# Four small moves in a two-layer kernel: the turn of the row maxima, the first packs, the routing logits and the experts' output buffers

## The chip, the core and the metric

One core of a Trainium2 chip runs the whole program. The metric is the device time of one execution in microseconds, as the median of several.

## The reference, cut to what matters

```python
# layer 0: x is [2, 1024, 128], 16 heads of 8
attn = softmax(causal(q_lat @ c_kv / sqrt(hs)))      # per head
x = x + attention(layernorm(x)) * silu(fp4_ffn(layernorm(x)))
# layer 1: a linear-attention transformer of 6 layers, gated by a mixture
logits = x @ gate_w                                   # [2048, 128] @ [128, 32]
topk_ids, topk_val = argmax(logits), max(logits)
routed = grouped_swiglu(sort_by_expert(x * sigmoid(topk_val)))   # 32 experts
x = x + transformer(xn) * silu(shared_swiglu(xn) + unsort(routed))
```

## The kernel before

The first stage works in eight items of four heads. Queries and keys are split in three bf16 parts, stored to DRAM and packed from there by 18 transfers an item. A first pass of 24 units per item makes scores and reduces them to row maxima on VectorE; a last piece of work called "top" turns the maxima on TensorE, VectorE splits them, and two transfers bring them into the packed queries. The second pass has 12 steps an item: scores, exponentials on ScalarE, values. The first pass of the next item is interleaved with it, in three places (sub 0, 1, 2) of every step, and two buffers p1 go round among all such pieces of work. Then a barrier, and the second stage: a transformer of 6 layers in slots, with the routing in its first slots; before the first slot TensorE makes projections, turns and the routing logits in a fixed order. At the end 48 tiles of sorted tokens go through their experts, ScalarE copies each result to one of four buffers, and SyncE stores them in pairs.

Of the kernel before, what the change touches and what calls it, by code (L numbers as in the profile page):

```python
# [10 lines left out]
ACT = mybir.ActivationFunctionType  # L11
# [88 lines left out]
PACKED = 16 * 2 * len(PAIRS)  # L100
PACK_RING = 4

def pack(sp, g, i, done):

    b, lo = i // 4, 4 * (i % 4)
    cols = slice(4 * T * (i % PACK_RING), 4 * T * (i % PACK_RING + 1))
    for r, pair in enumerate(PAIRS):
        for qk, dst in ((0, g.qpack), (1, g.kpack)):
            sp.dma_start(dst[r:KROWS:len(PAIRS), cols].rearrange("d (h t) -> d h t", t=T),
                         g.parts_dram[pair[qk], qk, D * lo:D * (lo + 4), b * T:(b + 1) * T].rearrange("(h d) t -> d h t", d=D)  # L110
                         ).then_inc(done, 16)
# [13 lines left out]
def attention_and_ffn(nc, g, new_sem, x, a, f):  # L125
# [19 lines left out]
    def units_at(G, sub):  # L145

        found = []
        for j in range(1, ITEMS):
            start, per = (0, 3) if j == 1 else (NS * (j - 1) - 3, 2)
            first_sub = 3 - per  # L150
            if start <= G < start + NU // per and sub >= first_sub:
                found.append(("max", j, (G - start) * per + sub - first_sub))
            if sub == 0 and G == start + NU // per:
                found.append(("top", j, 0))
        if sub == 0:
            found += [("wt", 0, n) for n, at in enumerate(WT_AT) if at == G]
            found += [("xt", 0, n) for n, at in enumerate(X_AT) if at + 4 == G]
            found += [("up", 0, 4 * b + k) for b, at in enumerate(UP_AT) if at == G for k in range(4)]
            found += [("turn", 0, t) for t, at in enumerate(TILE_AT) if at + 3 == G]
            found += [("down", 0, t) for t, at in enumerate(TILE_AT) if at + 4 == G]  # L160
            found += [("params", 0, 0)] if G == PARAMS_AT else []
        return found
# [71 lines left out]
    stored = [new_sem(f"parts_stored{b}") for b in range(B)]  # L234
    ones_in = new_sem("kpack_ones_in")
    packed_first = new_sem("packed_first")
    packed = new_sem("packed")

    with ExitStack() as ctx:
# [646 lines left out]
        with nc.Block() as block:  # L886
            @block.sync
            def _(sp):
                for b in range(4):
                    sp.dma_start(g.x[:, 4 * b:4 * b + 4, :], x[:, 4 * b:4 * b + 4, :]).then_inc(x_in[b], 16)  # L890
                sp.dma_start(w_gu[:, 0:4 * C].rearrange("p (g k) -> p g k", k=C), f.w_gate.rearrange("(g p) k -> p g k", p=WROWS)).then_inc(fw_in, 16)
                sp.dma_start(w_gu[:, 4 * C:8 * C].rearrange("p (g k) -> p g k", k=C), f.w_up.rearrange("(g p) k -> p g k", p=WROWS)).then_inc(fw_in, 16)
                sp.dma_start(w_dn[:, :], f.w_down).then_inc(fw_in, 16)
                sp.wait_ge(g.s_zero, 3)
                sp.dma_start(g.kpack[KROWS:SROWS, :].rearrange("p (r n) -> p r n", n=512),
                             g.ones16.unsqueeze(1).to_broadcast([3, PACK_RING * 4 * T // 512, 512])).then_inc(ones_in, 16)
                sp_stores(sp, 0)
                sp.wait_ge(stored[0], 16 * 6)
                pack(sp, g, 0, packed_first)
                pack(sp, g, 1, packed)  # L900
                sp_stores(sp, 1)
                for i in range(ITEMS):
                    sp_max(sp, i)
                    if i + 2 < ITEMS:
                        if i + 2 == 4:
                            sp.wait_ge(stored[1], 16 * 6)
                        sp.wait_ge(packed, PACKED * (i + 1))
                        after(sp, sc2_ready, i, 4 * NS, (3 - PACK_RING) * 4 * NS)
                        pack(sp, g, i + 2, packed)
                    if i == 2:  # L910
                        load_transformer_params(sp, g, f.next)
                    if i == 3:
                        clear_slots(sp, g)
                sp.wait_ge(max_row, 16 * ITEMS)

            @block.tensor
            def _(pe):
# [10 lines left out]
                pe.wait_ge(rest1, 8)  # L928
                pe.wait_ge(vkept, NQ)
                pe.wait_ge(g.s_mask, 3)  # L930
                pe.wait_ge(packed_first, PACKED)
                for u in range(NU):
                    pe_unit(pe, 0, u)
                pe_max(pe, 0)
# [50 lines left out]
            def _(pool):  # L985
# [4 lines left out]
                for v in v_now:  # L990
                    pool.memset(v[:, :, :, D:D + 1], 1.0).then_inc(v_staged, 1)
                    pool.memset(v[:, :, :, D + 1:], 0.0).then_inc(v_staged, 1)
                pool.wait_ge(vkept, NQ)
                pool_stage(pool, 0)
                for i in range(ITEMS):
# [18 lines left out]
def transformer_and_mixture(nc, g, new_sem, a):  # L1014
# [84 lines left out]
    m = Shared()  # L1099
    m.w_in = [new_sem(f"moe_w_in{i}") for i in range(RING)]  # L1100
    m.x_in = [new_sem(f"moe_x_in{i}") for i in range(4)]
    m.d_out = [new_sem(f"moe_d_out{i}") for i in range(2)]
    m.x_turned = new_sem("moe_x_turned")
    m.x_kept = new_sem("moe_x_kept")
    m.gu_ready = new_sem("moe_gu_ready")
# [28 lines left out]
    with ExitStack() as ctx:  # L1134
# [51 lines left out]
        w_now = by_parity[0].rearrange("p (s n) -> p s n", s=RING)  # L1186
        hs_t = by_parity[1][:, 0:2 * N].rearrange("p (c n) -> p c n", c=2)
        xs_buf = sum_space[:, 0:8 * C].rearrange("p (s c) -> p s c", s=8)
        d_buf = sum_space[:, 8 * C:12 * C].rearrange("p (s c) -> p s c", s=4)
        silu = sum_space[:, 12 * C:16 * C].rearrange("p (s n) -> p s n", s=2)  # L1190
        hid_t = feature_space[:, 0:4 * FI].rearrange("p (s n) -> p s n", s=4)
        xs_t = bv_now[:, 0:2 * P].rearrange("c (s n) -> c s n", s=2)
# [167 lines left out]
                last = pe.transpose(xn_banks[b][:, P * j:P * j + P], g.xn[:, 4 * b + j, :], g.ident)  # L1360
            last.then_inc(r.xn_turned, 1)

        def pe_route_gate(pe):
            pe.wait_ge(r.xn_kept, 4)
            pe.wait_ge(r.small_in, 64)
            pe.wait_ge(s.xt_ready, 3)
            for n in range(NT):
                last = pe.matmul(pb[0][:, E * n:E * n + E], xn_t[:, P * n:P * n + P], gate_w[:, :], start=True, stop=True)
            last.then_inc(r.logits_ready, 1)

        def pe_route_counts(pe):

# [6 lines left out]
        def pe_slot(pe, i1, i2, i3, i4):  # L1379
# [3 lines left out]
            for ch in range(NCH + 1):  # L1383
# [5 lines left out]
                    pe_scores(pe, *i2, ch, 1)  # L1389
                if i2 and ch > 0:  # L1390
                    pe_update(pe, *i2, ch - 1)
                if ch == 0:
                    if i2:
                        pe_den(pe, *i2)
# [139 lines left out]
        def dve_values(dve, l, k):  # L1534

            t = l * 4 + k
            if k == 0:
                dve_value_bias(dve, l)
                after(dve, s.ca_now, l, 2, 2)
                dve.wait_ge(s.zeroed, 2)  # L1540
            after(dve, s.v_proj, t, 1, 1)
# [95 lines left out]
        def dve_route_top(dve, ch):  # L1637

            wide = [P, NT, E]
            logit = pb[0][:, :].rearrange("p (n e) -> p n e", e=E)  # L1640
            if ch == 2:
                dve.wait_ge(r.logits_ready, 1)
                dve.wait_ge(r.iota_done, 4)
                dve.tensor_reduce(top[:, :], logit, X, ALU.max).then_inc(r.top_done, 1)
            if ch == 3:
                dve.wait_ge(r.top_done, 1)
                link(dve, dve.tensor_tensor(one_hot[:, :, :], logit, top[:, :].unsqueeze(2).to_broadcast(wide), ALU.is_equal))
            if ch == 4:
                link(dve, dve.tensor_tensor(one_hot[:, :, :], one_hot[:, :, :], place[:, :].unsqueeze(1).to_broadcast(wide), ALU.mult))
            if ch == 5:  # L1650
                link(dve, dve.tensor_reduce(slot_f[:, :], one_hot[:, :, :], X, ALU.max))
            if ch == 6:
                dve.tensor_tensor(one_hot[:, :, :], one_hot[:, :, :], slot_f[:, :].unsqueeze(2).to_broadcast(wide),
                                  ALU.is_equal).then_inc(r.one_hot_done, 1)

# [215 lines left out]
        def sp_keep(sp, pair):  # L1871
            sp.wait_ge(m.d_kept, 2 * pair + 2)
            two = ds_dram[2 * P * pair:2 * P * pair + 2 * P, :].rearrange("(j p) c -> p j c", p=P)
            lo_ = 2 * (pair % 2)
            sp.dma_start(two, d_buf[:, lo_:lo_ + 2, :]).then_inc(m.d_out[pair % 2], 16)

        def sp_experts(sp):

# [112 lines left out]
        def act_expert_step(act, k):  # L1991
            if k + 1 < NK:
                act_keep_x(act, k + 1)
            if 0 <= k - 3 < NK:
                act.wait_ge(m.d_ready, k - 2)
                if k - 3 >= 4:
                    act.wait_ge(m.d_out[(k - 3) // 2 % 2], 16 * ((k - 3) // 4))
                act.activation(d_buf[:, (k - 3) % 4, :], p_d[(k - 3) % 2][:, 0:C], ACT.Copy).then_inc(m.d_kept, 1)
            if k < NK:
                act.wait_ge(m.gu_ready, k + 1)  # L2000
                if k >= 2:
# [103 lines left out]
        with nc.Block() as block:  # L2105
# [16 lines left out]
            def _(pe):  # L2122
# [13 lines left out]
                pe_route_turn(pe, 3)  # L2136
                pe_values(pe, 0, 0)
                pe_first_turn(pe, 2)
                pe_route_gate(pe)
                pe_keys(pe, 0, 0)  # L2140
                pe_first_turn(pe, 3)
                slots(pe_slot, pe)

                pe_turn_x(pe, 0)
# [6 lines left out]
            def _(act):  # L2151
# [12 lines left out]
                act_xn_turned(act, 2)  # L2164
                act_xn_turned(act, 3)
                act_first_turned(act, 2)
                act_keys(act, 0, 0)
                act_first_turned(act, 3)
                slots(act_slot, act)

                act_keep_x(act, 0)
# [12 lines left out]
            @block.vector  # L2184
            def _(dve):
                mask = lambda o, i, m: dve.tensor_scalar(o, i, m, None, ALU.mult)
                dve_elu(dve, 0, 0, 0)
                dve_feature(dve, 0, 0, 0)
                dve_elu(dve, 0, 0, 1)
                dve_feature(dve, 0, 0, 1)  # L2190
                for v in DVE_VARS:
                    mask_q(dve, mask, 0, 0, v, s.qz_dve)
                dve_values(dve, 0, 0)
                dve_sum_keys(dve, 0, 0)
                dve_den(dve, 0, 0)
                slots(dve_slot, dve)
# [25 lines left out]
            def _(pool):  # L2222
# [28 lines left out]
                pool_final_rstd(pool, 3)  # L2251
                pool_final_affine(pool, 3)
                for out in m.d_out:
                    pool.wait_ge(out, 16 * (NK // 4))
                for n in range(NT):
                    pool.indirect_dma_start(out=routed[:, n, :], out_offset=None, in_=ds_dram,  # L2256
                                            in_offset=bass.IndirectOffsetOnAxis(ap=slot_of[:, n:n + 1], axis=0)).then_inc(f.gathered[n // 4], 16)
# [127 lines left out]
```

## Time and profile before

| what | value |
| --- | --- |
| time, median of 3 | 1274.24 us (1268.01 to 1276.32) |
| the profiled execution | 1273.14 us, span 1271.4 us |
| busy: PE, DVE, ACT, POOL | 1140.7, 861.6, 662.7, 359.4 us |
| granted TensorE clock 45 to 75 us, 75 to 119, 441 to 464, 464 to 500 | 0.50, 0.90, 0.72, 0.92 |
| first stage ends, first instruction after the barrier | 441.7 us |
| first item's 18 packs issued on SyncE | from 29.86 us, one every 0.70 us |
| last of the other things the first unit waits for (masks, parts, values) | 36.8 us |
| wait of TensorE for VectorE's mask (L1567) in chunks of the first slot | 0.61 to 0.73 us |
| experts, 1160 to 1244 us: PE, PEld busy, DMA share | 79.0, 73.1 us, 0.83 |
| indirect gathers on GpSimd at the end | 16, 1.25 us apart, 1243.8 to 1263.6 us |

The engines are PE (TensorE matmul), PEld (its weight loads), DVE (VectorE), ACT (ScalarE), POOL (GpSimd) and SP (SyncE); SPq is SyncE issuing transfers. A row names the line of the kernel, what is written and what is read. "idle before" is time in which the engine had nothing to run, with what ended it.

### The profile page before, as it was taken

What the parts mean: (1) busy time and instruction counts of PE and PEld (TensorE: products, weight loads), DVE (VectorE), ACT (ScalarE), POOL (GpSimd) and SP (SyncE); (2) the same over time, 40 slices, a digit from 0 to 9 for tenths busy, and PEclk for the clock granted to TensorE, in tenths of its full rate; (3) what the DMA queues carried; (4) which work ended last, traced back from release to release, by engine and by line L of the source; (5) the groups of instructions that cost most, each with busy time, mean ns of one, the idle gap of its engine ahead of it and who ended that gap; (6) DMA issues with size and microseconds to landing.
All of it is one profiled execution on the core that took longest, in us unless ns stands there. A gap on an engine that the chain in (4) does not pass through costs nothing.

```text
span 1271.4 us, 36091 instructions
## 1 busy us (share of the span) xinstructions
PE 1140.7 (90%) x14934; PEld 690.9 (54%) x14934; DVE 861.6 (68%) x2192; ACT 662.7 (52%) x1197; POOL 359.4 (28%) x346
## 2 busy tenths in 40 slices
PE   5678898889898698989999999999999999999996
PEld 3233344435343365655565666566566656658894
DVE  5668878787777437777767677777766777744534
ACT  4136675565666553555555545455565455534542
POOL 2001101111112202333333344444333334432414
PEclk9569999998989879999999999999999999989998
DMA  3311034101000000000000000000000000035782
GB/s 114 120 40 40 17 115 139 38 3 40 3 1 3 11 29 2 9 2 5 18 12 7 19 13 13 9 23 13 2 13 11 9 4 20 2 118 165 243 265 75
DMA packets 53121, 56.73 MB, mean 45 GB/s; under 512 B 6017, under 2 KB 40029, under 8 KB 52957
## 3 DMA queue, kind: packets, MB, share of 16 engines
q1 hardware_dynamic: 51197, 52.08, 13.6%
q8 instruction: 119, 1.95, 0.6%
q0 software_dynamic: 1024, 2.10, 0.6%
q14 instruction: 45, 0.37, 0.1%
q10 hardware_dynamic: 736, 0.23, 0.1%
HBM read 42.56 MB, written 11.73 MB: 43 GB/s over the span
## 4 chain that ended last, share of the span: by engine, by line
PE 46%; DVE 9%; issue 4%; POOL 2%; DMA 2%; ACT 1%; SPq 1%; POOLq 0%; DVEq 0%; ACTq 0%
PE lt_pa L1256 9%; PE lt_pb L1326 7%; PE lt_pb L1335 7%; PE lt_pn L1276 4%; PE lt_pn L1272 3%; PE lt_pj L1240 2%; PE lt_pj L1910 2%; DVE lt_a_m L1567 2%; PE lt_pst L1294 2%; PE lt_pj L1220 2%; PE lt_pb L1316 2%; DMA moe_sorted_out<-lt_sum_space 2%; PE lt_pj L1233 2%; DVE lt_xh L1628 1%; POOL lt_xs L2256 1%
## 5 line engine op out<-in xcount | busy, mean ns | idle before, releaser
L637 ACT ACTIVATE probs<-p 128x512 f32<-128x512 f32 (+3 forms) x384 | 178.9, 491 | 148.6 <-PE p L544 116.9
L662 DVE TENSOR_REDUCE rowmax<-p 128x2 f32<-128x256 f32 (+5 forms) x192 | 177.1, 953 | 68.5 <-PE p L528 67.7
L1567 DVE TENSOR_TENSOR lt_a_m<-lt_pa,g_tri_incl 128x512 f32<-128x512 f32 x192 | 132.5, 690 | 101.6 <-PE lt_pa L1256 100.6
L1256 PE MATMUL lt_pa<-lt_by_parity 32*64 32x128 f32 x3072 | 173.9, 296 | 14.3 <-DVE lt_a_m L1567 9.6
L1751 POOL TENSOR_TENSOR lt_rstd<-lt_rstd,g_minus_half 128x4 f32<-128x4 f32 x48 | 49.2, 1025 | 367.3 <-DVE lt_rstd L1607 367.3
L1256 PEld LDWEIGHTS lt_pa<-lt_by_parity 32*64 32x64 f32 x3072 | 79.9, 131 | 125.9 <-DVE lt_a_m L1567 56.2
L541 PE MATMUL p<-g_qpack,g_kpack 75*128 75x512 bf16 (+3 forms) x384 | 125.9, 342 | 16.3 <-ACT probs L637 8.1
L525 PE MATMUL p<-g_kpack,g_qpack 72*128 72x512 bf16 (+3 forms) x384 | 109.5, 359 | 17.9 <-DMA g_kpack<-parts_dram 9.8
L1326 PE MATMUL lt_pb<-lt_y_t,lt_w 128*128 128x512 f32 x192 | 101.4, 632 | 1.8 <-ACT g_attn L1471 1.8
L541 PEld LDWEIGHTS p<-g_qpack,g_kpack 75*128 75x128 bf16 x384 | 37.6, 99 | 108.8 <-ACT probs L637 63.1
L1335 PEld LDWEIGHTS lt_pb<-lt_w,g_attn 128*128 128x128 f32 x768 | 89.4, 192 | 10.5 <-issue 10.5
L1430 ACT ACTIVATE lt_feature_space<-lt_pj,g_cols_neg 128x512 f32<-128x512 f32 x48 | 32.9, 686 | 117.8 <-PE lt_pj L1212 85.6
L1449 ACT ACTIVATE lt_by_parity<-lt_pj 64x512 f32<-64x512 f32 x96 | 56.7, 590 | 63.7 <-PE lt_pj L1233 62.6
L1335 PE MATMUL lt_pb<-lt_w,g_attn 128*128 128x128 f32 x768 | 89.6, 275 | 0.0
L556 PE MATMUL po<-probs,v_now 128*32 128x512 f32 (+3 forms) x768 | 87.4, 523 | 0.3
L1276 PE MATMUL lt_pn<-lt_a_m,lt_by_parity 128*32 128x64 f32 x3072 | 83.4, 226 | 0.0
L1471 ACT ACTIVATE g_attn<-lt_pb,g_cols 128x512 f32<-128x512 f32 x96 | 63.7, 686 | 28.3 <-PE lt_pb L1326 28.0
L1590 DVE TENSOR_TENSOR lt_res<-lt_pb,lt_y_b 128x512 f32<-128x512 f32 x24 | 16.6, 691 | 85.9 <-PE lt_pb L1335 85.9
L1276 PEld LDWEIGHTS lt_pn<-lt_a_m,lt_by_parity 128*32 128x32 f32 x3072 | 52.1, 110 | 19.0 <-issue 2.7
L525 PEld LDWEIGHTS p<-g_kpack,g_qpack 72*128 72x128 bf16 x384 | 35.5, 104 | 48.8 <-DVE rowmax L662 21.5
L1465 ACT ACTIVATE lt_y_t<-lt_pb,g_cols 128x512 f32<-128x512 f32 x24 | 18.7, 778 | 82.8 <-PE lt_pb L1316 82.8
L528 PE MATMUL p<-g_mask_tok,g_ident 128*128 128x128 bf16 x256 | 59.3, 240 | 0.0
(328 smaller groups left out, 2268.0 us busy)
## 6 DMA issues: line engine op xcount, KB each, us to landing
lt_by_parity<-in_L_ffn_routed_w_dram SPq DMA_DIRECT2D x48, 384.0 KB, 4.1
g_qpack<-parts_dram SPq DMA_DIRECT2D x72, 64.0 KB
g_kpack<-parts_dram SPq DMA_DIRECT2D x72, 64.0 KB
moe_sorted_x<-g_zeros SPq DMA_DIRECT2D x6, 512.0 KB, 6.7
lt_w<-in_L_attn_W_dram SPq DMA_DIRECT2D x12, 256.0 KB, 2.8
lt_sum_space<-moe_sorted_x SPq DMA_DIRECT2D x24, 128.0 KB, 4.1
moe_sorted_out<-lt_sum_space SPq DMA_DIRECT2D x24, 128.0 KB, 4.2
parts_dram<-probs SPq DMA_DIRECT2D x6, 256.0 KB, 3.4
```

The costliest lines, as they stand in the source:

```text
L525: last = pe.matmul(buf[:, bank, 0:w], q_at(i, h, qt * P, P, KROWS), k_at(i, h, lo, w, KROWS), start=True, stop=not diag)
L528: last = pe.matmul(buf[:, bank, w - P:w], g.ident16, g.mask_tok16, start=False, stop=True)
L541: last = pe.matmul(p2[n % 2][:, P * j:512], k_at(i, r, kt * P, P), q_at(i, r, 512 * q + P * j, 512 - P * j), start=True, stop=kt < 4 * q)
L556: last = pe.matmul(po[32 * r:32 * r + 32, P * j:512], v_now[i % 2][:, r, kt, :], probs[:, 4 * (s % 2) + r, P * j:512], start=kt == 0, stop ...
L637: act.activation(probs[:, 4 * (s % 2) + r, P * j:512], p2[n % 2][:, P * j:512], ACT.Exp).then_inc(exp_done, 1)
L662: dve.tensor_reduce(rowmax[:, h:h + n, qt], src, X, ALU.max).then_inc(sc1_reduced, 1)
L1256: last = pe.matmul(pa[64 * par:64 * par + 64, bank, P * slot:P * slot + P], k_t[k % 2][rows_, CH * ch:CH * ch + CH], qz[k % 2][rows_, par: ...
L1276: last = pe.matmul(out[32 * r:32 * r + 32, :], v_st[k % 2][:, ch, r, w, :], a_m[:, ch % 2, r % 2, r // 2, w, :], start=first and w == 0, s ...
L1326: pe.matmul(pb[c % 2][:, :], w1[:, P * c:P * c + P], y1_t[:, :], start=True, stop=True).then_inc(s.h_ready, 1)
L1335: last = pe.matmul(pb[0][:, P * j:P * j + P], h_t[:, c, P * j:P * j + P], w2[:, c, :], start=c == 0, stop=c == 3)
L1471: act.activation(h_t[:, c, :], pb[c % 2][:, :], ACT.Gelu, bias=g.cols[:, B1 + 4 * l + c:B1 + 4 * l + c + 1]).then_inc(s.gelu_done, 1)
L1567: dve.tensor_tensor(a_m[:, ch % 2, :, :, :, :].rearrange("p b s w i -> p b (s w) i"), pa[:, :, 0:VAR * CH].rearrange("p r (v i) -> p r v i ...
```

## The change

Seven of the eight "top" pieces move from sub 0 to sub 1 of their step. Six of the first item's 18 packs are issued by GpSimd, with a semaphore of their own. The routing logits are made in four parts, in chunks 0 to 3 of the first slot, after the keys and the first update; VectorE's use of them is two chunks later. The fourth turn comes before the keys, and on VectorE the value bias and the values come ahead of the masked queries. The experts' output has eight buffers of its own instead of four inside another tile.

```diff
-def pack(sp, g, i, done):
+def pack(sp, g, i, done, pairs=range(len(PAIRS))):
...
-    for r, pair in enumerate(PAIRS):
+    for r in pairs:
+        pair = PAIRS[r]
...
-            if sub == 0 and G == start + NU // per:
+            if sub == 1 and G == start + NU // per:
                 found.append(("top", j, 0))
...
-                pack(sp, g, 0, packed_first)
+                pack(sp, g, 0, packed_first, range(0, 6))
                 pack(sp, g, 1, packed)
...
-                pe.wait_ge(packed_first, PACKED)
+                pe.wait_ge(packed_first, PACKED - 16 * 6)
+                pe.wait_ge(packed_pool, 16 * 6)
...
+                pool.wait_ge(ones_in, 16)
+                pool.wait_ge(stored[0], 16 * 6)
+                pack(pool, g, 0, packed_pool, range(6, 9))
                 pool.wait_ge(vkept, NQ)
                 pool_stage(pool, 0)
...
-        d_buf = sum_space[:, 8 * C:12 * C].rearrange("p (s c) -> p s c", s=4)
+        d_buf = sb("moe_d", [P, 8, C])
...
-        def pe_route_gate(pe):
-            pe.wait_ge(r.xn_kept, 4)
-            pe.wait_ge(r.small_in, 64)
-            pe.wait_ge(s.xt_ready, 3)
-            for n in range(NT):
+        def pe_route_gate(pe, ch):
+            if ch == 0:
+                pe.wait_ge(r.xn_kept, 4)
+                pe.wait_ge(r.small_in, 64)
+                pe.wait_ge(s.xt_ready, 3)
+            for n in range(4 * ch, 4 * ch + 4):
                 last = pe.matmul(pb[0][:, E * n:E * n + E], xn_t[:, P * n:P * n + P], gate_w[:, :], start=True, stop=True)
-            last.then_inc(r.logits_ready, 1)
+            if ch == 3:
+                last.then_inc(r.logits_ready, 1)
...
                 if i2 and ch > 0:
                     pe_update(pe, *i2, ch - 1)
+                if i2 == (0, 0) and ch < 4:
+                    pe_route_gate(pe, ch)
...
             if k == 0:
-                dve_value_bias(dve, l)
+                if l > 0:
+                    dve_value_bias(dve, l)
...
-            if ch == 2:
+            if ch == 4:
                 dve.wait_ge(r.logits_ready, 1)
...
-            lo_ = 2 * (pair % 2)
-            sp.dma_start(two, d_buf[:, lo_:lo_ + 2, :]).then_inc(m.d_out[pair % 2], 16)
+            lo_ = 2 * (pair % 4)
+            sp.dma_start(two, d_buf[:, lo_:lo_ + 2, :]).then_inc(m.d_out[pair % 4], 16)
...
-                if k - 3 >= 4:
-                    act.wait_ge(m.d_out[(k - 3) // 2 % 2], 16 * ((k - 3) // 4))
-                act.activation(d_buf[:, (k - 3) % 4, :], p_d[(k - 3) % 2][:, 0:C], ACT.Copy).then_inc(m.d_kept, 1)
+                if k - 3 >= 8:
+                    act.wait_ge(m.d_out[(k - 3) // 2 % 4], 16 * ((k - 3) // 8))
+                act.activation(d_buf[:, (k - 3) % 8, :], p_d[(k - 3) % 2][:, 0:C], ACT.Copy).then_inc(m.d_kept, 1)
...
                 pe_first_turn(pe, 2)
-                pe_route_gate(pe)
+                pe_first_turn(pe, 3)
                 pe_keys(pe, 0, 0)
-                pe_first_turn(pe, 3)
                 slots(pe_slot, pe)
...
+                dve_value_bias(dve, 0)
                 dve_elu(dve, 0, 0, 0)
                 dve_feature(dve, 0, 0, 0)
                 dve_elu(dve, 0, 0, 1)
                 dve_feature(dve, 0, 0, 1)
+                dve_values(dve, 0, 0)
                 for v in DVE_VARS:
                     mask_q(dve, mask, 0, 0, v, s.qz_dve)
-                dve_values(dve, 0, 0)
```

## Rows read from the trace of the kernel before

**Rows 1.** One line's view, L534, the eight turns of the row maxima; waits are us, times.

```profile
L534 PE MATMUL p<-g_ident,rowmax x8: 269/269/372, 69.2 to 390.0; 128*32 128x128 f32 x8
...
  DVE rowmax L662: 29.0, 16
```

**Rows 2.** Timeline, first packs and first slot; start us, us, engine, line, operation.

```profile
29.86 0.66 SPq L109 DMA_DIRECT2D g_kpack<-parts_dram  x1
...
41.72 0.66 SPq L109 DMA_DIRECT2D g_qpack<-parts_dram  x1
...
43.69 0.27 PE L525 MATMUL p<-g_kpack,g_qpack 72*128 72x128 bf16 x1 [9.77 <-DMA g_kpack<-parts_dram]
...
454.98 6.28 PE L1368 MATMUL lt_pb<-lt_gate_w,lt_xn_t 128*128 128x32 f32 x32 [1.60 <-ACT g_xn_t L1479]
...
463.75 1.49 PE L1256 MATMUL lt_pa<-lt_by_parity 32*64 32x128 f32 x16
```

**Rows 3.** Waits, 1050 to 1271 us; us in total, times, longest.

```profile
PE lt_pn L1922 <- ACT lt_sum_space L1998: 2.8, 3, 1.2
```

More of the change, by code:

```diff
@@ L236, in attention_and_ffn @@
     packed_first = new_sem("packed_first")
+    packed_pool = new_sem("packed_pool")
     packed = new_sem("packed")
@@ L1101, in transformer_and_mixture @@
     m.x_in = [new_sem(f"moe_x_in{i}") for i in range(4)]
-    m.d_out = [new_sem(f"moe_d_out{i}") for i in range(2)]
+    m.d_out = [new_sem(f"moe_d_out{i}") for i in range(4)]
     m.x_turned = new_sem("moe_x_turned")
@@ L1644, in dve_route_top @@
                 dve.tensor_reduce(top[:, :], logit, X, ALU.max).then_inc(r.top_done, 1)
-            if ch == 3:
+            if ch == 5:
                 dve.wait_ge(r.top_done, 1)
                 link(dve, dve.tensor_tensor(one_hot[:, :, :], logit, top[:, :].unsqueeze(2).to_broadcast(wide), ALU.is_equal))
-            if ch == 4:
+            if ch == 6:
                 link(dve, dve.tensor_tensor(one_hot[:, :, :], one_hot[:, :, :], place[:, :].unsqueeze(1).to_broadcast(wide), ALU.mult))
-            if ch == 5:
+            if ch == 6:
                 link(dve, dve.tensor_reduce(slot_f[:, :], one_hot[:, :, :], X, ALU.max))
-            if ch == 6:
+            if ch == 7:
                 dve.tensor_tensor(one_hot[:, :, :], one_hot[:, :, :], slot_f[:, :].unsqueeze(2).to_broadcast(wide),
@@ L2166, in _ @@
                 act_first_turned(act, 2)
+                act_first_turned(act, 3)
                 act_keys(act, 0, 0)
-                act_first_turned(act, 3)
                 slots(act_slot, act)
@@ L2253, in _ @@
                 for out in m.d_out:
-                    pool.wait_ge(out, 16 * (NK // 4))
+                    pool.wait_ge(out, 16 * (NK // 8))
                 for n in range(NT):
```

## The prediction

> TensorE sets the pace in all three stretches that the change touches, and four terms count.
>
> Row maxima. The 16 waits of the eight turns count TensorE and its weight loads together, so about 14.5 us for TensorE, 1.8 us a turn [rows 1]. Seven of the eight turns are moved behind the values of the step before and one score matmul pair, roughly 1.5 us of ready work. VectorE needs that time to finish the last reductions anyway, so the wait is filled, not pushed on; I take 1.3 us a turn, 9 us.
>
> First packs. SyncE issues 18 transfers one behind the other, 0.70 us apart, and TensorE starts 2 us after the last issue, having waited 9.8 us [rows 2]. Everything else it needs is ready by 37 us. Six transfers less on SyncE bring the last of its twelve forward by 4.2 us. GpSimd has to issue its six in 7.5 us to keep up; its indirect issues at the kernel's end are 1.25 us apart, so it about does. I take 3.5 us.
>
> Gate logits. 6.3 us of TensorE work stand between the values and the keys, and the first scores start only at 463.75 [rows 2]. Moved into four chunks of the first slot, each quarter (1.6 us) meets a wait of 0.6 to 0.7 us for VectorE's mask. So some 2.7 us are hidden, and the earlier bias and values on VectorE give about 1 us more: 4 us.
>
> Experts. TensorE waits only 2.8 us for ScalarE, which waits for the stores [rows 3]; 1.5 us of that come back. The gathers at the end keep their length.
>
> The sum is 18 us; for overlaps that give something back I take off 3 us. The strongest way to a slower kernel: GpSimd's six transfers land some 6 us later than SyncE's did, and the logits lengthen the first slot by their full 6.3 us while the maxima's waits only move to the next bank, which gives 1280 us.
>
> I predict 1259 us, range 1250 to 1268; faster by over 1% 0.58, within 1% 0.40, slower by over 1% 0.02.

## The result and the profile after

The whole change was measured twice, each time against the kernel before on the same chip.

| | before, median | after, median | ratio, 95% interval |
| --- | --- | --- | --- |
| first time, 6 executions each | 1273.58 us | 1263.83 us | 0.9847 [0.9808, 0.9885] |
| again, 11 and 6 executions | 1275.82 us | 1251.16 us | 0.9811 [0.9778, 0.9844] |

The first ratio leaves out, as a slow state, three of its six executions, at 1267 to 1270 us, though they lie on the same line of time against granted clock as the others (below), and with all six the medians above are 0.8% apart. The first profiled execution (1269.9 us, span 1268.2, mean clock 0.945) is one of these three. So the rows below are from it where they tell of order and waits, and the profile of the second measurement (span 1255.2 us) stands beside it where the clock matters.

The kernel came out faster in both sessions, by 1.5 and 1.9% by the ratios. Both medians lie inside the forecast range of 1250 to 1268 us.

The issues of the first packs before; each pair issues a query transfer and then a key transfer:

```profile
29.10 0.72 SPq L109 DMA_DIRECT2D g_qpack<-parts_dram  x1
...
41.02 0.65 SPq L109 DMA_DIRECT2D g_kpack<-parts_dram  x1
```

So the first of the 18 is at 29.10 us and the last at 41.02. The issue at 29.86 is the second, and the one at 41.72 in [rows 2] is already the next item's; TensorE started 2.7 us after the last issue, not 2. The timeline after, where the first packs are issued and the first unit starts; it answers to [rows 2]:

```profile
29.70 0.72 SPq L110 DMA_DIRECT2D g_qpack<-parts_dram  x1
30.38 0.82 POOL L110 DMA_DIRECT2D g_qpack<-parts_dram  x1 [14.57 <-DMA parts_dram<-g_v_aug]
...
33.39 0.56 POOL L110 DMA_DIRECT2D g_kpack<-parts_dram  x1
...
37.44 0.65 SPq L110 DMA_DIRECT2D g_kpack<-parts_dram  x1
...
40.24 0.26 PE L527 MATMUL p<-g_kpack,g_qpack 72*128 72x128 bf16 x1 [5.76 <-DMA g_kpack<-parts_dram]
```

GpSimd has issued its six by 34 us. SyncE issues the last of its twelve at 37.44 us, 3.6 us before the last of the eighteen, and the first unit starts 3.45 us sooner than at 43.69, 2.8 us after the last issue (2.7 before). SyncE's first issue was 0.6 us later in this execution; counted from that issue, the first unit starts after 10.5 us and not after 14.6.

The line's view of the turn of the maxima after, answering to [rows 1]:

```profile
L536 PE MATMUL p<-g_ident,rowmax x8: 269/270/373, 65.8 to 380.4; 128*32 128x128 f32 x8
...
  DVE rowmax L664: 7.7, 8
```

The waits fell from 29.0 to 7.7 us, TensorE and its weight loads counted together. Of these the first turn, which was not moved, keeps its own 3.4 us. The last turn comes at 380.4 us in place of 390.0.

The start of the first slot after, same columns:

```profile
451.59 0.98 PE L1262 MATMUL lt_pa<-lt_by_parity 32*64 32x128 f32 x16
452.50 1.08 PE L1375 MATMUL lt_pb<-lt_gate_w,lt_xn_t 128*128 128x32 f32 x8
...
457.04 1.08 PE L1375 MATMUL lt_pb<-lt_gate_w,lt_xn_t 128*128 128x32 f32 x8
...
459.61 1.08 PE L1375 MATMUL lt_pb<-lt_gate_w,lt_xn_t 128*128 128x32 f32 x8
```

The first flip is the matmul with which TensorE opens the second stage. The first scores start 14.7 us after it (436.9) and not 22.0 after it (441.7). A quarter of the logits takes 1.08 us, where the whole block had taken 6.28 us.

The waits of ScalarE and TensorE after, in the experts (1144.4 to 1240 us, in the first profile; us in total, times, longest), answering to [rows 3]:

```profile
ACT lt_sum_space L2014 <- PE lt_pj L1921: 19.2, 41, 0.8
...
PE lt_pa L1913 <- DMA lt_sum_space<-moe_sorted_x: 1.8, 3, 1.0
...
ACT lt_moe_d L2009 <- PE lt_pst L1933: 0.5, 1, 0.5
```

ScalarE waited for the stores before the change; now it does not, and TensorE has a small wait for tokens instead. From the first to the last copy of the experts' output it is 82.7 us, not 85.1.

All four parts can so be seen where they act. What does not fit is the end: the first output of the last step of the transformer's first slot came 10.7 us sooner than before (477.3 us, not 488.0), and that of the last slot only 1.2 us sooner (1144.4, not 1145.6). The order of the work is the same in between. The granted clock is not. Here is the line of it on the three pages, 40 slices of each span, in tenths of full speed; first the kernel before, then the first profile of the change, then the second:

```profile
PEclk9569999998989879999999999999999999989998
```

```profile
PEclk9579999999897899989998999999999999979999
```

```profile
PEclk9569999999898899999999999999999999989998
```

### The profile page after: what moved, and what is told of

Its sections match the earlier page's. It is cut to its first block, busy times and chain, and to the rows that moved or that the text cites. A ratio compares the mean times of both kernels' runs of the same rounds, so it can differ in the third digit from the quotient of the medians.

```text
span 1268.2 us, 36088 instructions
## 1 busy us (share of the span) xinstructions
PE 1149.1 (91%) x14934; PEld 692.0 (55%) x14934; DVE 864.5 (68%) x2192; ACT 664.9 (52%) x1197; POOL 363.3 (29%) x352
## 3 DMA queue, kind: packets, MB, share of 16 engines
q1 hardware_dynamic: 50957, 51.69, 13.6%
## 4 chain that ended last, share of the span: by engine, by line
PE 47%; DVE 9%; issue 4%; POOL 2%; DMA 2%; ACT 1%; SPq 1%; POOLq 0%; DVEq 0%; ACTq 0%
PE lt_pa L1262 10%; PE lt_pb L1332 7%; PE lt_pb L1341 7%; PE lt_pn L1282 4%; PE lt_pn L1278 3%; PE lt_pj L1921 2%; PE lt_pj L1246 2%; PE lt_pst L1300 2%; DVE lt_a_m L1578 2%; PE lt_pj L1226 2%; PE lt_pj L1239 2%; PE lt_pb L1322 2%; DVE lt_xh L1639 1%; DMA lt_sum_space<-moe_sorted_x 1%; POOL lt_xs L2267 1%
## 5 line engine op out<-in xcount | busy, mean ns | idle before, releaser
L1332 PE MATMUL lt_pb<-lt_y_t,lt_w 128*128 128x512 f32 x192 | 104.4, 648 | 0.3 <-ACT g_attn L1481 0.3
L1341 PEld LDWEIGHTS lt_pb<-lt_w,g_attn 128*128 128x128 f32 x768 | 89.4, 192 | 10.5 <-issue 10.5
```

Source lines behind the costliest of these rows:

```text
L1332: pe.matmul(pb[c % 2][:, :], w1[:, P * c:P * c + P], y1_t[:, :], start=True, stop=True).then_inc(s.h_ready, 1)
L1341: last = pe.matmul(pb[0][:, P * j:P * j + P], h_t[:, c, P * j:P * j + P], w2[:, c, :], start=c == 0, stop=c == 3)
```

## The experiments

Each part of the change was run alone, and then the whole change, and the whole change without the turn of the maxima. "At equal clock" means here: with the effect of the granted clock on the time taken out, by the fit in the section on the whole change.

### The turn of the maxima alone

```diff
-            if sub == 0 and G == start + NU // per:
+            if sub == 1 and G == start + NU // per:
```

> The kernel before with the turn of the row maxima one third of a step later, and nothing else of the change. Theory A (the wait is filled): TensorE's wait for VectorE in front of the eight turns falls from 13.3 us to under 5, and some of it comes back at the next unit's buffer; from the second item's turn to the last one the stretch is 4 to 8 us shorter at equal clock, so the kernel is 4 to 8 us faster, ratio 0.994 to 0.997. Theory B (the wait only moves to the next buffer, and the 6 us between the two traces come from the granted clock, 0.89 against 0.96 in one item): ratio 0.999 to 1.001, and the waits at L525 for VectorE grow by what those at the turn lose.

Measured: median 1274.29 us against 1273.90, ratio 0.9987 [0.9964, 1.0011]. In its trace the stretch from the first to the last turn is 312.7 us, not 320.8, with a clock of 0.96 and not 0.94. The stretch after it, from the last turn to the last exponential, is longer. The windows of it (us, busy time of PE, PEld, DVE, ACT, POOL with instructions, granted clock, DMA share, GB/s), before and then with the turn moved:

```profile
390.50:431.80 41.30, 34.89 (x265) 14.13 (x257) 28.69 (x93) 28.19 (x73) 11.96 (x13) 1.00 0.01 2
```

```profile
396.00:411.00 15.00, 14.17 (x69) 5.37 (x67) 11.27 (x37) 7.60 (x20) 4.57 (x5) 0.54 0.00 1
...
382.20:428.30 46.10, 39.17 (x255) 15.69 (x254) 28.77 (x93) 28.26 (x74) 11.94 (x13) 0.85 0.01 2
```

Nearly the same work (255 matmuls, before 265) takes 46.1 us in place of 41.3, and in this window the clock is granted at half, 1.2 and not 2.4 GHz, from 397 to 410 us. TensorE's waits from the first turn to the last tell what was filled; before, then with the turn moved:

```profile
PE p L534 <- DVE rowmax L662: 11.9, 7, 2.5
PE p L525 <- DVE rowmax L662: 5.4, 11, 1.0
...
PE p L479 <- POOL hid_q L791: 1.2, 3, 0.8
PE p L525 <- DVE max_rest L669: 0.2, 1, 0.2
```

```profile
PE p L525 <- DVE rowmax L662: 5.7, 12, 1.0
...
PE p L479 <- POOL hid_q L791: 2.2, 3, 1.3
PE p L534 <- DVE rowmax L662: 1.8, 3, 1.0
PE p L487 <- DVE rowmax L662: 1.6, 3, 0.6
PE p L525 <- DVE max_rest L669: 1.5, 1, 1.5
```

In front of the moved turns 10.1 us of waiting are gone, as theory A has it. At the next unit's buffer (L525, for rowmax) the wait hardly grew, 5.4 and 5.7 us. But waits in other rows did, by some 4.7 us in all: L487 for VectorE's maxima is new, L525 waits for VectorE's split of them (max_rest), and L479 waits longer for GpSimd and for VectorE (3.1 and 3.6 us). TensorE's idle time in the whole stretch says the same (the windows' columns are those above):

```profile
69.20:390.00 320.80, 283.36 (x1998) 132.68 (x1999) 239.19 (x488) 191.50 (x414) 37.80 (x58) 0.94 0.15 43
```

```profile
69.10:381.90 312.80, 281.31 (x2009) 130.71 (x2010) 238.76 (x490) 191.55 (x414) 37.70 (x58) 0.96 0.15 44
```

It fell from 37.4 to 31.5 us, by 5.9 and not by 10.1; it is 36.8 to 37.4 us in all five traces with the turn in its old place and 31.4 to 31.7 in all three with it moved. So theory B's claim that the wait moves on holds for some 4 of the 10 us, though mostly not to the place that it named, and by the medians nothing was gained at the clock as it was granted.

### The logits alone

Its edit is the diff above without the parts on packs, turn of the row maxima and buffers.

> The kernel before with the logits in four parts in the first slot, the fourth turn ahead of the keys, and the earlier bias and values on VectorE. Theory A (order): the first scores start about 7 us sooner after the first flip (14.7 us instead of 22.0), the first slot is up to 2 us longer, so 4 to 6 us faster, ratio 0.995 to 0.997. Theory B (clock): the block of logits took 6.3 us only because the granted clock stood at 0.50 there, as it did until 470 us; where that dip is not, the kernel of before needs 4.1 us for it and its first slot is 3 us shorter as well, so that the new order is worth 0 to 2 us at equal clock, ratio 0.998 to 1.000. If the dip belongs to the old order and is found there in every trace, A's number holds for a reason of B.

Measured: median 1270.82 us, ratio 0.9968 [0.9952, 0.9985]. From the first flip to the first scores, and from there to the first slot's output, in the windows of three kernels. Before:

```profile
441.70:463.75 22.05, 20.40 (x141) 18.39 (x141) 7.54 (x12) 12.03 (x21) 6.11 (x7) 0.73 0.20 56
463.75:487.95 24.20, 20.50 (x424) 11.59 (x424) 15.40 (x31) 10.88 (x16) 2.81 (x2) 0.88 0.01 2
```

With the packs alone, so the old order of the logits, the two stretches are 21.96 and 24.08 us, at a clock of 0.73 and 0.89. Turn of the row maxima alone, the old order too:

```profile
438.20:457.05 18.85, 17.26 (x141) 15.24 (x141) 7.54 (x12) 11.94 (x21) 6.05 (x7) 0.86 0.23 66
457.05:479.05 22.00, 18.31 (x424) 10.99 (x424) 15.31 (x31) 10.87 (x16) 2.80 (x2) 0.98 0.01 3
```

Logits alone, the new order:

```profile
442.96:456.54 13.58, 13.09 (x109) 11.24 (x109) 8.84 (x11) 11.02 (x20) 6.42 (x7) 0.87 0.31 90
456.54:482.22 25.68, 22.30 (x456) 15.10 (x456) 16.99 (x33) 11.53 (x17) 2.80 (x2) 0.97 0.01 3
```

The old order takes 46.3 us for both stretches at a clock of 0.73 and 0.88, and 40.9 us where the clock is 0.86 and 0.98; the new one takes 39.3 us, at 0.87 and 0.97. So 1.6 us are the order's, and 5.4 go with the clock. The line's view of the logits says the same, before and then with only the turn moved:

```profile
L1368 PE MATMUL lt_pb<-lt_gate_w,lt_xn_t x32: 268/401/402, 455.0 to 460.9; 128*128 128x32 f32 x32
```

```profile
450.96 3.73 PE L1368 MATMUL lt_pb<-lt_gate_w,lt_xn_t 128*128 128x32 f32 x32 [1.59 <-ACT g_xn_t L1479]
```

The block is 6.28 us at the lower clock and 3.73 at the higher. A half clock through that whole block was there in three of four traces of the old order (13.6 us each, among them the one with the buffers alone), and in none of four of the new. Even so the kernel did not keep the 7 us: between the first slot's output and the twelfth slot's it took 323.0 us, not 319.6, with more short stretches at half clock. Theory B's size at equal clock (0 to 2 us) holds. The measured ratio lies in theory A's range all the same, for the mean clock of these executions was 0.9538 against 0.9508 before.

### The packs alone

Its edit is the diff above, parts `pack`, `packed_pool` and the GpSimd lines.

> The kernel before with six of the first item's eighteen packs issued by GpSimd. Both theories: the first unit starts at 40.2 us instead of 43.7 and the first exponential at 72.4 instead of 75.8, 3.5 us, ratio 0.997. If the later items take it back (their packs are issued sooner too, so nothing should): 0.999 to 1.000. The order of the transformer's start is the old one, so this trace is also a second sample of the clock there: theory A expects no certain dip, theory B at equal clock the block of logits in 4.1 us.

Measured: median 1267.40 us, ratio 0.9943 [0.9922, 0.9964]. The first unit starts at 39.7 us and the first exponential at 71.7 us, 4.0 and 4.1 us sooner. The stretch from the first to the last exponential is about as long as before (357.0 us, before 356.3). So both theories' 3.5 us are there at the start. The ratio says 7 us; the mean granted clock of these executions is 0.9551, that of before 0.9508, and by the fit below 4.3 us go with this difference. The half clock at the logits was found again, against A's expectation that it be chance.

### The buffers alone

Its edit is the diff above, parts `m.d_out`, `d_buf`, `sp_keep` and the copies.

> The kernel before with eight output buffers for the experts in place of four. Theory A: ScalarE's 20 us of waiting for the stores go, and of them only TensorE's 2.8 us come back, ratio 0.998. Rival: the stretch is bound by the transfers (DMA share 0.83), and the wait moves from ScalarE to TensorE's wait for weights or tokens: ratio 1.000. This trace is also a third sample of the clock at the transformer's start in the old order.

Measured: median 1269.38 us, ratio 0.9963 [0.9942, 0.9983]. Both stretches run at the full clock, so their windows are a clean comparison. The experts before, from the start of the first copy to the end of the last:

```profile
1155.70:1241.10 85.40, 80.41 (x676) 76.20 (x675) 41.02 (x140) 43.52 (x148) 25.00 (x21) 1.00 0.83 250
```

With eight buffers:

```profile
1155.40:1237.40 82.00, 80.05 (x676) 76.08 (x675) 41.14 (x140) 45.24 (x148) 24.98 (x21) 1.00 0.85 260
```

That is 3.4 us less (85.1 and 81.7 us from start to start of these copies) for the same 80 us of TensorE work. The transfers were not the bound: their share goes from 0.83 to 0.85. ScalarE's wait for the stores and TensorE's waits in the stretch, before and after, show why it is more than the 2.8 us of [rows 3]:

```profile
ACT lt_sum_space L1998 <- DMA moe_sorted_out<-lt_sum_space: 20.2, 15, 2.8
...
PE lt_pn L1922 <- ACT lt_sum_space L1998: 2.8, 3, 1.2
PE lt_pb L1326 <- ACT g_attn L1471: 1.8, 1, 1.8
```

```profile
PE lt_pa L1902 <- DMA lt_sum_space<-moe_sorted_x: 0.9, 2, 0.7
...
PE lt_pb L1326 <- ACT g_attn L1471: 0.3, 1, 0.3
```

ScalarE's other work stood in line behind its waits for the stores, and TensorE waited for that too. The timeline before shows it: ScalarE idles 1.92 us for a store, then makes without a pause what was queued behind, and TensorE has waited 1.78 us for the last of it.

```profile
1177.80 0.28 ACT L1998 ACTIVATE lt_sum_space<-lt_pn 128x128 f32<-128x128 f32 x1 [1.92 <-DMA moe_sorted_out<-lt_sum_space]
...
1179.66 1.27 ACT L1471 ACTIVATE g_attn<-lt_pb,g_cols 128x512 f32<-128x512 f32 x2
...
1180.40 1.98 PE L1326 MATMUL lt_pb<-lt_y_t,lt_w 128*128 128x512 f32 x4 [1.78 <-ACT g_attn L1471]
```

The rival falls.

### The whole change again

> The whole change once more, with twice as many runs as at first, so that time and mean granted clock can be set side by side. Over 77 runs of the kernels so far the span follows the granted clock with 10.0 us for every 0.01, and at equal clock the parts alone are worth 3.9 us (maxima), 0.6 us (logits), 2.0 us (packs) and 3.6 us (buffers), 10.1 us together. Theory A (the parts add up, the clock goes its own way): at equal clock the whole change is 10 to 11 us faster, and the ratio is 0.988 to 0.992. Rival (the parts help each other, as the 15 us less of the first six runs have it): at equal clock 14 us or more, ratio 0.985 or less.

Measured: median 1251.16 us, ratio 0.9811 [0.9778, 0.9844]. Set beside the clock: a line fitted by least squares to span and mean granted clock of all 111 executions whose clock is on record, with one constant for each kernel and one slope for all (a straight line that is only shifted from kernel to kernel), leaves 1.7 us of scatter. The slope is 9.9 ± 0.4 us for each 0.01 of clock.

| kernel | executions | mean clock | mean span | at equal clock, against before |
| --- | --- | --- | --- | --- |
| before | 46 | 0.9505 | 1272.1 us | 0 |
| turn alone | 12 | 0.9462 | 1272.4 us | -4.0 ± 0.6 us |
| logits alone | 12 | 0.9538 | 1267.9 us | -0.9 ± 0.6 us |
| packs alone | 12 | 0.9551 | 1265.3 us | -2.3 ± 0.6 us |
| buffers alone | 12 | 0.9522 | 1266.5 us | -3.9 ± 0.6 us |
| all but the turn | 5 | 0.9558 | 1258.4 us | -8.5 ± 0.8 us |
| whole change | 12 | 0.9567 | 1254.7 us | -11.3 ± 0.6 us |

The parts add up to 11.1 us, and the whole is 11.3; the difference of the two is known to ± 1.3 us only. One thing is hidden in the pooled rows: the parts were run in one session, the whole change in two others, the second of them on another chip. With a constant for each session, the slope is 9.6 us, the kernel before is 1.0 ± 0.6 us slower in the second session than in that of the parts, and the second six executions of the whole change are 13.0 ± 1.0 us faster than the kernel before beside them. So theory A holds by the pooled rows, and some 2 us of help among the parts, short of the rival's 14, cannot be ruled out. Theory A's ratio missed, since the second six executions had a mean clock of 0.9603, which the theory had no account of.

### The whole change without the turn

```diff
-            if sub == 1 and G == start + NU // per:
+            if sub == 0 and G == start + NU // per:
```

> The whole change with the turn of the row maxima put back to its old place. Theory A (the maxima's gain at equal clock is real, but the denser first stage is granted a lower clock, 0.946 against 0.951 in the runs of that part alone, and so it nets nothing): at equal clock this kernel is 4 us slower than the whole change, its mean clock is higher by 0.003 to 0.005, and the measured times of the two are within 2 us. Rival (the lower clock of the maxima's runs was chance): the clocks are the same and this kernel is 4 us slower.

Measured: median 1259.81 us, ratio 0.9877 [0.9857, 0.9897], so 8.6 us slower than the whole change in the same session. At equal clock it is 2.8 ± 0.9 us slower, or 3.6 ± 1.0 against the executions of that session alone. Theory A's second half falls outright: its mean clock is not higher than that of the whole change but lower, 0.9558 against 0.9603. The turn's lower clock when alone is no fixed property of it. The rival's same clocks are not there either, though its 4 us lie within the error.

One thing is regular in the traces. The half clock in the last item (395 to 409 us in the first profile, 397 to 410 with the turn alone, 391 to 398 in the second profile) is in all three traces with the turn moved, and in none of five without. From the start of the last turn to the start of the last exponential those five take 42.0 us, the three 44.4 to 46.8 us. At the same time the half clock from about 282 to 296 us in most of the others is short or missing in the three, and so is a shorter one between 189 and 201 us. How the clock nets out over a whole run was different from one session to the next.

## Why the prediction was right, and where its terms were not

The kernel was forecast at 1259 us and measured at 1263.8 and 1251.2 us in two sessions, 9.8 and 24.7 us below the kernel before. The main cause is the sum of four savings, 11.3 ± 0.6 us at equal granted clock: the turn of the row maxima a third of a step later 4.0, eight output buffers 3.9, the first packs issued by two engines 2.3, the logits behind the keys 0.9, each measured with that part alone. Equal clock means a straight line through the time and the mean granted clock of 111 executions of seven kernels, 9.9 us for each 0.01. The rest goes for the most part with the granted TensorE clock: in the second session its mean over a run was 0.9603, and 0.9496 in the kernel before beside it, which is 10.6 us by that line. Whether the change raised the clock or the session did is open, for single parts and the whole were not run in one session.

The forecast took 15 us off: 18 for the four terms, less 3 for overlaps that give something back. Its mechanism was right in that each of the four parts saves time where it was said to. Its sizes were not: the terms of 9, 3.5, 4 and 1.5 us measured 4.0, 2.3, 0.9 and 3.9 at equal clock, no give-back is seen in their sum, and the clock stood in no term. That the total came near is in part luck: two terms more than twice too large, one less than half of what it brought, and a clock with which the same change came out 10 us faster in one session and 25 in the other.

**Row maxima, forecast 9 us: too large.** The step was that TensorE waits 1.8 us for VectorE in front of each turn (1.7 by its own rows), and that ready work fills 1.3 us of it, so that the wait is not pushed on. The wait in front of the turns did go: with the turn alone moved, TensorE waits 1.8 us in front of the seven moved turns, and not 11.9. But some 4 of these 10 us came back as waits of other matmuls in the same stretch, for VectorE's maxima above all, and TensorE's idle time from the first to the last turn fell only from 37.4 to 31.5 us. This is the part of the step that failed. The 8.1 us by which that stretch shortened (312.7 against 320.8 us) are partly clock, for it was 0.96 there against 0.94. In time at equal clock the turn is worth 4.0 us alone and 2.8 us beside the others. And in all three traces of kernels with the turn moved, TensorE's clock is at half for 7 to 14 us soon after the last turn, and from there to the last exponential it takes 44.4 to 46.8 us in place of 42.0. Alone, the turn gained nothing that can be measured: 1274.3 us against 1273.9.

**First packs, forecast 3.5 us: right at the spot.** The step was that the last pack arrives sooner by six issues of SyncE, 4.2 us, if GpSimd keeps up. The last issue had been read one too late, for the one at 41.72 us is the next item's and the last of the 18 comes at 41.02; the saving does not depend on it. Counted from SyncE's first issue, the first unit starts after 10.3 to 10.5 us in the traces with six packs on GpSimd, and after 14.6 before. GpSimd's six take 0.56 to 0.82 us each and not the 1.25 feared. SyncE's first issue itself came 0.2 to 0.6 us later in those traces, so the first unit starts 3.45 to 4.0 us sooner. At equal clock 2.3 ± 0.6 us of it are seen at the end; where the rest stays is open. The Trainium skill, DMA: Bandwidth & Descriptors, section "Issuing engines are not separate DMA queues", says that issuing on several engines saves only the time of initiating the transfers. The traces agree: the 4.1 to 4.3 us saved from the first issue on are six issues of 0.70 us.

**Logits, forecast 4 us: mis-sized for want of the clock.** The step was that a 6.3 us block leaves the path, 2.7 us of it hidden in waits for VectorE's mask. But the 6.3 us were read while the granted clock stood at 0.50; in a trace with full clock there the block takes 3.7 us. And almost nothing was hidden: from the first scores to the first slot's output it took 22.0 us before, where the clock was 0.98, and 25.7 us after, which is nearly all of the four quarters of 1.08 us. What stayed is the earlier start of the first scores, 13.6 us after the first matmul of the second stage instead of 18.9. Together the two stretches went from 40.9 to 39.3 us, and the equal-clock gain of the kernel with this part alone is 0.9 us.

**Experts, forecast 1.5 us: too small.** The step took TensorE's 2.8 us of waiting for the output copies as the most that could come back. But ScalarE's 20 us of waiting for stores delayed its other results as well, and for one of them, made right after a wait of 1.9 us for a store, TensorE waited 1.8 us. TensorE's waits for both kinds were 4.6 us, and 0.3 are left, with 0.9 us of waiting for tokens besides. With eight buffers the 85.1 us from the first to the last copy became 81.7 us, at a clock of 1.00 in both.

**The strongest way to a slower kernel** had GpSimd's transfers late, the logits on the path in full, and the maxima's waits moved on. The transfers were not late. The logits did lengthen the first slot by 3.7 us, but the earlier start paid for it. Of the maxima's waits some 4 of 10 us moved on.

**The clock.** In the kernel before, TensorE is busy for 6.4 of the 7 us up to 454 us, at full clock, and then at half clock for 13.0 of 13.1 us in which it is busy all the time:

```profile
447.00:454.00 7.00, 6.39 (x68) 4.90 (x66) 3.80 (x7) 6.38 (x12) 1.88 (x1) 1.00 0.17 52
455.90:469.00 13.10, 13.01 (x62) 9.16 (x65) 2.63 (x4) 5.94 (x8) 0.00 (x0) 0.50 0.00 1
```

These are windows of the kernel before: us, busy time of PE, PEld, DVE, ACT, POOL, then the granted clock, 0.50 being 1.2 GHz and 1.00 being 2.4. What it did before the clock fell was work, with one gap of 1.6 us ahead of the logits. The Trainium skill, TensorE: Matmul & The Clock Gate, section "What's actually happening", says that the throttled state is the default and that activity releases it. These rows do not fit that alone: activity of 13 us did not release it here. The barrier between the stages does fit: TensorE was idle for 7.7 us up to 441.7, and the clock was 0.55 in the 4.3 us after it, in which TensorE was busy, and 1.00 from 446 us. What sets the other dips, no run here shows.

## What to carry to other kernels

Before a block of TensorE work is priced from the trace, read the granted clock of its own stretch: the same 32 matmuls took 6.3 us in one trace and 3.7 in another. Set several executions' spans beside their mean clocks before the parts of a change are compared; here the span of one kernel ran from 1244.7 to 1268.2 us with its mean clock, more than the whole change is worth, and at equal clock the parts added up to the whole (11.1 and 11.3 us, with an error of 1.3 on the difference). When a wait is filled, look at the idle time of the whole stretch and not at the row of the wait alone: 10.1 us left that row here, and 5.9 us left the stretch. ScalarE's wait for a store cost more than TensorE's wait for the next copy showed (3.4 against 2.8 us), for it held up what was queued behind it.

## What the runs showed of the hardware that was not expected

- The span of this one-core program falls with its mean granted clock, by 9.9 us for 0.01, on lines of one slope through 111 executions of seven kernels, with 1.7 us of scatter.
- The same kernel's mean clock was between 0.945 and 0.966 over twelve executions, while 46 executions of the kernel before had 0.947 to 0.957.
- The clock falls to half for 3 to 14 us at places that come back from trace to trace of kernels with the same order of work (282 to 296 us, 452 to 469 us), while TensorE is busy for 10.2 of 12 and 13.0 of 13.1 us. With one small transpose a third of a step later, the first of these was short or missing in three traces of three, and one of 7 to 14 us stood at 391 to 410 us, where none had been.
- GpSimd issued a plain transfer of 64 KB in 0.56 us (0.82 the first), SyncE one every 0.70 us.
